# A graph network with segment sums on one core: row marks of the sums in one VectorE pass with two pointers, receivers' row marks on ScalarE

## The chip, the cores and the metric

The kernel runs on one core of one Trainium2 chip. The metric is the device time of one execution in microseconds; the median of the runs counts. One execution was also profiled, and all rows below come from that one.

## The reference

Four graph layers are applied one after another to `x` (50000 nodes, 64 features, float32), each added to its input and followed by a layer norm. There are 50000 edges (`src`, `dst`), sorted by `dst`, each with a weight. The part that the change touches belongs to the first layer, an attention in which every edge weight goes through a softmax over the edges with the same target and one with the same source:

```python
def segment_softmax(v, idx, num_segments):
    m = jax.ops.segment_max(v, idx, num_segments=num_segments)
    ex = jnp.exp(v - m[idx])
    s = jax.ops.segment_sum(ex, idx, num_segments=num_segments)
    return ex / (s[idx] + 1e-16)
...
val_i = segment_softmax(val, dst, n)
val_j = segment_softmax(val, src, n)
e = val_i + val_j
alpha = segment_softmax(e.astype(jnp.float32), src, n)
msg = alpha[:, None] * x[src]
out = jax.ops.segment_sum(msg, dst, num_segments=n)
return jax.nn.relu(out)
```

The sources are not sorted, so a sum by source is a scatter-add into 50000 places. The kernel also needs the number of edges that each node receives (the histogram of `dst`).

## The kernel before

Nodes and edges lie as a table of 128 partitions by T = 392 columns. A node number is split into a row (0 to 127) and a column (0 to 391). A sum by source is made on TensorE: for one column of 128 edges, `hp` is a 128 by 128 matrix whose row of an edge is 1 at the row of its source, times that edge's value, and `hj` is 128 by 392, with a 1 at the column of its source. The product of the two, accumulated in PSUM over all 392 columns (`pa`), is the table of sums. The histogram is the same with 16-bit marks of the receivers, `dp` and `dj`, into `ph`.

The phase is `sums_and_isolated_rows`, and it runs twice. In its first call (`first` is true) it sums the exponentials `exj` of the edges and makes the histogram; in its second it sums the second softmax's exponentials, which lie in `meta`, and has no histogram. Each call goes over NG = 56 groups of G = 7 columns. Per group:

- GpSimd issues seven indirect gathers of the table values into `gv` (L831). It waits for nothing but a bound that is far away, and `gv` holds all 392 columns.
- VectorE (`differences`, L1056 or L1058 to L1064) makes `dif` from `gv`, and ScalarE (`exps`, L923) its exponential.
- VectorE makes all seven row marks in one `tensor_tensor` of 896 elements, `oneh` (`row_marks`, L1069). ScalarE multiplies them by the exponentials, seven Copy activations with a scale pointer (`scaled`, L933), into `hp`.
- VectorE makes the seven column marks `hj` (`column_marks`, L1083), each a `tensor_scalar` of 392 elements with one pointer.
- In the first call alone, VectorE makes `dp` in one `tensor_tensor` of 896 elements (L1074) and `dj` in seven `tensor_scalar` (L1076), both in `receiver_marks`.
- TensorE runs `histogram` (L850, first call alone) and then `scatter` (L844).

Beside it the rows of nodes without edges are put through the later layers, since these need nothing from edges: 24 such steps in the first call, 32 in the second, spread over the 56 groups. A group that has such a step is called a tick here, a group without one a plain group. In a tick VectorE has eight more passes of 448 elements, TensorE transposes and small products, and ScalarE their evictions. Each engine's order in a group is written out by hand in a loop over `i`. What matters of it, for the step `n` that belongs to group `i`:

- VectorE: `centre(n)`, `rows_out(n-2)`, `differences(i)`, `row_marks(i)`, `variance1(n)`, `column_marks(i)`, `first_rows(n)`, `receiver_marks(i)`, `second_rows(n-1)` (L1101), `variance2(n-1)` (L1105).
- ScalarE: `squares1(n)`, `rows5(n-2)`, `exps(i)`, `deviation1(n)`, `turned2(n-2)`, `hidden(n-1)` (L952), `scaled(i)`, `rows3(n-2)` (L983), `rows2(n-1)` (L958), `squares2(n-1)` (L962), `turned1(n)`, `deviation2(n-1)`.
- TensorE: `back_turn(n-2)` (L881), `front_hidden(n-1)` (L865), `back_project(n-2)` (L889), `front_out(n-1)` (L873), `front_turn(n)` (L858), then `histogram(i)` and `scatter(i)`.

So at the end of a tick `second_rows` on VectorE adds what `rows2` on ScalarE has evicted of the product `op` that `front_out` made on TensorE. `hp`, `hj`, `dp` and `dj` have two buffers each.

Of the kernel before, what the change touches and what calls it, by code (L numbers as in the profile page):

```python
# [20 lines left out]
ALU = mybir.AluOpType  # L21
ACT = mybir.ActivationFunctionType
AX = mybir.AxisListType
F32 = mybir.dt.float32
I32 = mybir.dt.int32
F16 = mybir.dt.float16

P = 128
# [6 lines left out]
G = 7  # L35
T = 392
NG = T // G
# [33 lines left out]
def build(nc, x, src, dst, ef, ew, W1, b1, W2, b2, Ws, bs, Wr, br, aw, ab, gamma, beta, out):  # L71
    ctx = ExitStack()
    with ctx:
# [6 lines left out]
        def sb(name, shape, dt=F32, c=ctx):  # L80
            return c.enter_context(nc.sbuf_tensor(fresh(name), shape, dt))
# [16 lines left out]
        meta = meta_all[:, 0:T, :]  # L98
# [583 lines left out]
        def sums_and_isolated_rows(first, n0, n1):  # L682
# [15 lines left out]
            with ExitStack() as c1:  # L698
# [6 lines left out]
                gv = sb("gv", [P, T], F32, c1)  # L705
                dif = sb("dif", [P, G], F32, c1)
                zero = sb("zero", [P, P], F32, c1)
                one = sb("oneh", [P, G, P], F32, c1)
                hp = sb("hp", [P, 2, G, P], F32, c1)
                hj = sb("hj", [P, 2, G, T], F32, c1)  # L710
                if first:
                    jh = sb("jh", [P, T], F16, c1)
                    zh = sb("zh", [P, P], F16, c1)
                    dp = sb("dp", [P, 2, G, P], F16, c1)
                    dj = sb("dj", [P, 2, G, T], F16, c1)
                else:
                    low = sb("low", [P, P], F32, c1)
                    pidx = sb("pidx", [P, 1], F32, c1)
                    cum = sb("cum", [P, T], F32, c1)
                    ed = sb("ed", [P, 2, T], F32, c1)  # L720
                    eq_i = sb("eqi", [P, 2, T], I32, c1)
                    eq_f = sb("eqf", [P, 2, T], F32, c1)
                    er = sb("er", [P, 2, T], F32, c1)
                    ef_ = sb("efx", [P, 2, T], F32, c1)
# [24 lines left out]
                def cols(g):  # L749
                    return slice(g * G, (g + 1) * G)  # L750
# [16 lines left out]
                with nc.Block() as block:  # L767
# [66 lines left out]
                    def _(pe):  # L834
# [10 lines left out]
                            last.then_inc(s_mm, 1)  # L845

                        def histogram(g):
                            pe.wait_ge(s_mark, g + 1)
                            for t in range(G):
                                last = nc.tensor.matmul(ph[:, 0:T], dp[:, g % 2, t, :], dj[:, g % 2, t, :], start=False, stop=False)  # L850
                            last.then_inc(s_count, 1)
# [64 lines left out]
                    def _(act):  # L916
# [6 lines left out]
                            A.activation(e, dif[:, :], ACT.Exp).then_inc(s_exp, 1)  # L923
                            act.drain()

                        def scaled(g):
                            act.wait_ge(s_oneh, g + 1)
                            if g >= 2:
                                act.wait_ge(s_mm, g - 1)
                            for t in range(G):  # L930
                                j = g * G + t
                                e = exj[:, j:j + 1] if first else meta[:, j, ALPHA:ALPHA + 1]
                                last = A.activation(hp[:, g % 2, t, :], one[:, t, :], ACT.Copy, scale=e)  # L933
                            last.then_inc(s_hp, 1)

                        def squares1(n):
                            act.wait_ge(s_cen, n + 1)
# [47 lines left out]
                        for i in range(NG + 2):  # L985
                            n = tick.get(i, -1)
                            if 0 <= n < NN:
                                squares1(n)
                            if n >= 2:
                                rows5(n - 2)  # L990
                            if i < NG:
                                exps(i)
                            if 0 <= n < NN:
                                deviation1(n)
                            if n >= 2:
                                turned2(n - 2)
                            if 0 <= n - 1 < NN:
                                hidden(n - 1)
                            if i < NG:
                                scaled(i)  # L1000
                            if n >= 2:
                                rows3(n - 2)
                            if 0 <= n - 1 < NN:
                                rows2(n - 1)
                                squares2(n - 1)
                            if 0 <= n < NN:
                                turned1(n)
                            if 0 <= n - 1 < NN:
                                deviation2(n - 1)

                    @block.vector
                    def _(dve):
# [51 lines left out]
                            V.tensor_tensor(dif[:, :], dif[:, :], vi[:, cols(g)], ALU.add).then_inc(s_dif, 1)  # L1064

                        def row_marks(g):
                            if g:
                                dve.wait_ge(s_hp, g)
                            V.tensor_tensor(one[:, :, :], iota_p[:, :].unsqueeze(1).broadcast_to([P, G, P]), skey[:, cols(g), 1:2].broadcast_to([P, G, P]), ALU.is_equal).then_inc(s_oneh, 1)  # L1069

                        def receiver_marks(g):
                            if g >= 2:
                                dve.wait_ge(s_count, g - 1)
                            V.tensor_tensor(dp[:, g % 2, :, :], iota_p[:, :].unsqueeze(1).broadcast_to([P, G, P]), dkey[:, cols(g), 0:1].broadcast_to([P, G, P]), ALU.is_equal)  # L1074
                            for t in range(G):
                                last = V.tensor_scalar(dj[:, g % 2, t, :], jh[:, :], dkey[:, g * G + t, 1:2], None, ALU.is_equal)  # L1076
                            last.then_inc(s_mark, 1)

                        def column_marks(g):
                            if g >= 2:  # L1080
                                dve.wait_ge(s_mm, g - 1)
                            for t in range(G):
                                last = V.tensor_scalar(hj[:, g % 2, t, :], iota_j[:, :], skey[:, g * G + t, 2:3], None, ALU.is_equal)  # L1083
                            last.then_inc(s_hj, 1)
# [68 lines left out]
                        for i in range(NG + 2):  # L1153
                            n = tick.get(i, -1)
                            if 0 <= n < NN:
                                centre(n)
                            if n >= 2:
                                rows_out(n - 2)
                            if i < NG:
                                differences(i)  # L1160
                                row_marks(i)
                            if 0 <= n < NN:
                                variance1(n)
                            if i < NG:
                                column_marks(i)
                            if 0 <= n < NN:
                                first_rows(n)
                            if i < NG and first:
                                receiver_marks(i)
                            if 0 <= n - 1 < NN:  # L1170
                                second_rows(n - 1)
                                variance2(n - 1)
                            if i == 1 and not first:
                                row_numbers()
                            dve.drain()
# [1619 lines left out]
```

## Time and profile before

| | |
|---|---|
| time, median of 3 runs | 5526.43 us (5515.55 to 5526.81) |
| profiled execution | 5493.74 us, span 5491.6 us |
| busy share over the span: PE, DVE, ACT, POOL | 49%, 64%, 49%, 68% |
| mean granted TensorE clock over the span | 0.651 of full speed |
| first call of the phase, in the span | about 687 to 1281 us |
| second call | about 1287 to 1867 us |

PE is TensorE, PEld its weight load, DVE VectorE, ACT ScalarE, POOL GpSimd, SP the engine that issues plain DMAs. A clock of 1.0 is the full 2.4 GHz. Busy shares of the whole span say little here, since the change touches two stretches that make up about a fifth of it; what binds is to be read in these stretches.

### The profile page before, as it was taken

How to read it: one execution, taken by the hardware profiler on the slowest of the kernel's cores; microseconds unless marked ns; L12 is line 12 of the kernel's file. 1: busy time of each engine (PE TensorE's matmuls, PEld its weight loads, DVE VectorE, ACT ScalarE, POOL GpSimd, SP SyncE). 2: the span in 40 equal slices, each digit the busy share in tenths (PEclk: the TensorE clock that was granted, in tenths of full speed). 3: DMA queues.
4: the chain of work that ended last, by engine and by line, in shares of the span. 5: the costliest groups of instructions: out<-in, count | busy, mean ns of one | idle time of the engine just before them, and what ended most of it. 6: DMA issues, size and time to landing. Idle time of an engine off the chain costs nothing. (4 is left out here: it accounts for less than half of the span.)

```text
span 5491.6 us, 51831 instructions
## 1 busy us (share of the span) xinstructions
PE 2697.3 (49%) x11690; PEld 1876.4 (34%) x11690; DVE 3516.0 (64%) x7665; ACT 2690.3 (49%) x7064; POOL 3731.4 (68%) x3545
## 2 busy tenths in 40 slices
PE   1888779997999512325888455502222122220000
PEld 1555445554666312323565354402221011110000
DVE  5999878885777535553333455467777677775544
ACT  2888644444666324444555455575444455551000
POOL 1777577774777267775776677588885676636776
PEclk9888889997998756655555555555555555555555
DMA  1444312222323474432333455464443344432222
GB/s 56 137 140 141 101 51 72 69 65 62 101 95 95 176 233 104 96 95 85 106 103 96 106 128 129 110 213 119 109 113 96 116 142 139 139 123 72 74 74 71
DMA packets 589044, 597.68 MB, mean 109 GB/s; under 512 B 397982, under 2 KB 478269, under 8 KB 581584
## 3 DMA queue, kind: packets, MB, share of 16 engines
q1 hardware_dynamic: 475616, 490.61, 28.1%
q0 software_dynamic: 113136, 103.92, 9.4%
q8 instruction: 93, 1.52, 0.1%
q14 instruction: 199, 1.63, 0.1%
HBM read 270.84 MB, written 323.46 MB: 108 GB/s over the span
## 5 line engine op out<-in xcount | busy, mean ns | idle before, releaser
L1619 POOL DMA_INDIRECT gx<-rows,meta x392 | 521.5, 1330 | 122.7 <-issue 119.3
L844 PE MATMUL pa<-hj,hp 128*128 128x392 f32 x1568 | 568.6, 517 | 37.5 <-DVE hj L1083 37.4
L2473 POOL DMA_INDIRECT gx<-rows,meta x392 | 414.0, 1056 | 201.2 <-issue 110.7
L831 POOL DMA_INDIRECT gv<-tab_m,meta x392 | 427.6, 1091 | 161.2 <-issue 119.2
L1339 POOL DMA_INDIRECT xo<-x_rows,meta x392 | 398.9, 1018 | 193.4 <-issue 119.2
L831 POOL DMA_INDIRECT gv<-tab_s,meta x392 | 415.1, 1059 | 119.7 <-issue 119.7
L530 POOL DMA_INDIRECT xg<-in_x_dram,meta x392 | 399.2, 1018 | 137.9 <-issue 109.5
L2691 POOL DMA_INDIRECT gx<-rows,idx x392 | 391.6, 999 | 136.5 <-issue 123.1
L2218 POOL DMA_INDIRECT gx<-rows,meta x392 | 381.2, 972 | 140.1 <-issue 119.2
L1991 POOL DMA_INDIRECT gx<-rows,meta x392 | 374.0, 954 | 131.9 <-issue 119.3
L2484 PE MATMUL bnp<-hq,meta 128*1 128x128 f32 x784 | 171.8, 411 | 499.3 <-ACT hq L2532 499.3
L844 PEld LDWEIGHTS pa<-hj,hp 128*128 128x128 f32 x1568 | 311.2, 203 | 261.0 <-DVE hj L1083 52.1
L550 PE MATMUL pt<-hj,hp 128*128 128x392 f32 x784 | 342.2, 599 | 5.2 <-DVE tbl L639 5.2
L1350 PE MATMUL bnp<-xi,iso 128*1 128x64 f32 x784 | 86.5, 307 | 463.5 <-ACT hh L1375 463.5
L2089 DVE SCALAR_TENSOR_TENSOR acc<-acc,meta,gx 128x64 f32<-128x64 f32 x392 | 111.9, 286 | 311.9 <-DMA gx<-rows,meta 285.3
L2484 PEld LDWEIGHTS bnp<-hq,meta 128*1 128x1 f32 x784 | 90.8, 121 | 580.4 <-ACT hq L2532 521.7
L1083 DVE TENSOR_SCALAR hj<-iota_j,skey 128x392 f32<-128x392 f32 x784 | 276.4, 422 | 0.0
L1206 ACT ACTIVATE sq<-y 128x448 f32<-128x448 f32 x56 | 32.3, 576 | 436.4 <-DVE y L1202 436.4
L639 DVE TENSOR_TENSOR tbl<-tbl,pt 128x392 f32<-128x392 f32 x392 | 219.9, 561 | 38.5 <-PE pt L550 5.2
L2235 PE MATMUL pj<-wsr,xT 65*128 65x128 f32 x786 | 188.7, 433 | 103.4 <-ACT xT L2282 103.4
L1350 PEld LDWEIGHTS bnp<-xi,iso 128*1 128x1 f32 x784 | 78.6, 122 | 469.9 <-ACT hh L1375 469.9
L550 PEld LDWEIGHTS pt<-hj,hp 128*128 128x128 f32 x784 | 178.4, 234 | 137.2 <-issue 54.9
(544 smaller groups left out, 8506.9 us busy)
## 6 DMA issues: line engine op xcount, KB each, us to landing
sums<-acc SPq DMA_DIRECT2D x49, 1024.0 KB, 4.0
rows<-o SPq DMA_DIRECT2D x168, 224.0 KB, 2.1
srow<-srcT_d SPq DMA_DIRECT2D x56, 448.0 KB, 4.4
erow<-encT_d SPq DMA_DIRECT2D x56, 448.0 KB, 5.2
rows<-o SPq DMA_DIRECT2D x56, 448.0 KB, 3.6
lx<-rows SPq DMA_DIRECT2D x112, 224.0 KB, 2.9
gx<-rows,meta POOLq DMA_INDIRECT x1568, 2.8
sums<-acc SPq DMA_DIRECT2D x112, 224.0 KB, 2.4
```

The costliest lines, as they stand in the source:

```text
L530: pool.indirect_dma_start(out=xg[:, c % 4, j - c * G, :], out_offset=None, in_=x, in_offset=bass.IndirectOffsetOnAxis(ap=meta[:, j, DIDX:D ...
L550: last = nc.tensor.matmul(pt[:, t, 0:T], hp[:, g % 2, t, :], hj[:, g % 2, t, :], start=True, stop=True)
L831: pool.indirect_dma_start(out=gv[:, j:j + 1], out_offset=None, in_=tab_m if first else tab_s, in_offset=bass.IndirectOffsetOnAxis(ap=meta[ ...
L844: last = nc.tensor.matmul(pa[:, 0:T], hp[:, g % 2, t, :], hj[:, g % 2, t, :], start=False, stop=False)
L1083: last = V.tensor_scalar(hj[:, g % 2, t, :], iota_j[:, :], skey[:, g * G + t, 2:3], None, ALU.is_equal)
L1339: pool.indirect_dma_start(out=xo[:, c % 3, j - c * GW, :], out_offset=None, in_=x_rows, in_offset=bass.IndirectOffsetOnAxis(ap=meta[:, j, ...
L1619: pool.indirect_dma_start(out=gx[:, g % NB, t, :], out_offset=None, in_=T3s, in_offset=bass.IndirectOffsetOnAxis(ap=meta[:, j, SROW:SROW + ...
L1991: pool.indirect_dma_start(out=gx[:, c % NB, t, :], out_offset=None, in_=T1, in_offset=bass.IndirectOffsetOnAxis(ap=meta[:, c * G + t, SROW ...
L2218: pool.indirect_dma_start(out=gx[:, c % NB, t, :], out_offset=None, in_=T2, in_offset=bass.IndirectOffsetOnAxis(ap=meta[:, c * G + t, SROW ...
L2473: pool.indirect_dma_start(out=gx[:, c % NB, t, :], out_offset=None, in_=T4, in_offset=bass.IndirectOffsetOnAxis(ap=meta[:, c * GW + t, SRO ...
L2484: last = nc.tensor.matmul(bnp[0:1, 0:2 * D], meta[:, g * GW + t, MEND:MEND + 1], hq[:, g % 2, t, :], start=False, stop=False)
L2691: pool.indirect_dma_start(out=gx[:, k, t, :], out_offset=None, in_=T5, in_offset=bass.IndirectOffsetOnAxis(ap=idx[:, k, t:t + 1], axis=0)) ...
```

## The change

- The tile `oneh` and ScalarE's `scaled` are gone. VectorE's `row_marks(g)` now writes `hp` itself: per column one `tensor_scalar` of 128 elements with two pointers (is equal to the row of the source, times the exponential), in float32, seven to a group. It waits for the exponentials of its own group (`s_exp`), and it moves behind `column_marks`.
- In the first call `dp` is made by ScalarE, in a new `receiver_marks`: seven activations Abs of (row minus index) into a 16-bit tile `far`, a drain, one Relu of 1 minus that over 896 elements, and a drain. It stands where `scaled` stood. What is left on VectorE, the seven passes of `dj`, is now `receiver_columns`.
- TensorE's `histogram` waits for both.
- In the second call ScalarE has nothing in the place of `scaled`.

```diff
                         def histogram(g):
+                            pe.wait_ge(s_oneh, g + 1)
                             pe.wait_ge(s_mark, g + 1)
...
-                        def scaled(g):
-                            act.wait_ge(s_oneh, g + 1)
+                        def receiver_marks(g):
+                            for t in range(G):
+                                A.activation(far[:, t, :], iota_p[:, :], ACT.Abs, bias=dkey[:, g * G + t, 0:1], scale=-1.0)
                             if g >= 2:
-                                act.wait_ge(s_mm, g - 1)
-                            for t in range(G):
-                                j = g * G + t
-                                e = exj[:, j:j + 1] if first else meta[:, j, ALPHA:ALPHA + 1]
-                                last = A.activation(hp[:, g % 2, t, :], one[:, t, :], ACT.Copy, scale=e)
-                            last.then_inc(s_hp, 1)
+                                act.wait_ge(s_count, g - 1)
+                            act.drain()
+                            A.activation(dp[:, g % 2, :, :], far[:, :, :], ACT.Relu, bias=ones[:, 0:1], scale=-1.0).then_inc(s_oneh, 1)
+                            act.drain()
...
-                            if i < NG:
-                                scaled(i)
+                            if i < NG and first:
+                                receiver_marks(i)
...
                         def row_marks(g):
-                            if g:
-                                dve.wait_ge(s_hp, g)
-                            V.tensor_tensor(one[:, :, :], iota_p[:, :].unsqueeze(1).broadcast_to([P, G, P]), skey[:, cols(g), 1:2].broadcast_to([P, G, P]), ALU.is_equal).then_inc(s_oneh, 1)
-
-                        def receiver_marks(g):
+                            dve.wait_ge(s_exp, g + 1)
+                            for t in range(G):
+                                j = g * G + t
+                                e = exj[:, j:j + 1] if first else meta[:, j, ALPHA:ALPHA + 1]
+                                last = V.tensor_scalar(hp[:, g % 2, t, :], iota_p[:, :], skey[:, j, 1:2], e, ALU.is_equal, ALU.mult)
+                            last.then_inc(s_hp, 1)
+
+                        def receiver_columns(g):
                             if g >= 2:
                                 dve.wait_ge(s_count, g - 1)
-                            V.tensor_tensor(dp[:, g % 2, :, :], iota_p[:, :].unsqueeze(1).broadcast_to([P, G, P]), dkey[:, cols(g), 0:1].broadcast_to([P, G, P]), ALU.is_equal)
...
                             if i < NG:
                                 differences(i)
-                                row_marks(i)
...
                             if i < NG:
                                 column_marks(i)
+                                row_marks(i)
...
                             if i < NG and first:
-                                receiver_marks(i)
+                                receiver_columns(i)
```

## Rows read from the trace of the kernel before

**Rows 1.** Busy time by stretch: PE, PEld, DVE, ACT, POOL; clock; DMA share.
```profile
687.00:1281.00 594.00, 520.45 (x2286) 331.21 (x2286) 480.01 (x1180) 280.76 (x761) 427.46 (x392) 0.92 0.22 66
1287.00:1867.00 580.00, 528.35 (x2262) 349.49 (x2262) 414.61 (x985) 336.40 (x865) 415.12 (x392) 0.88 0.28 90
```

**Rows 2.** Timeline at the last gather and last difference of either call.
```profile
1232.73 0.94 POOL L831 DMA_INDIRECT gv<-tab_m,meta  x1 [0.30 <-issue]
...
1246.81 0.16 DVE L1056 TENSOR_TENSOR dif<-wt,gv 128x7 f32<-128x7 f32 x1
...
1820.70 0.94 POOL L831 DMA_INDIRECT gv<-tab_s,meta  x1 [0.30 <-issue]
...
1836.66 0.16 DVE L1058 TENSOR_SCALAR dif<-gv 128x7 f32<-128x7 f32 x1
```

**Rows 3.** Waits in the first call: total us, times, longest.
```profile
DVE y L1101 <- ACT o L958: 62.9, 24, 8.8
...
DVE dif L1056 <- DMA gv<-tab_m,meta: 11.3, 6, 2.9
...
ACT o L958 <- PE op L873: 6.6, 8, 1.5
```

**Rows 4.** Waits in the second call.
```profile
DVE y L1101 <- ACT o L958: 99.0, 32, 7.3
...
ACT o L958 <- PE op L873: 9.1, 12, 1.3
```

**Rows 5.** Timeline, first call: a tick's end and the plain group after it.
```profile
953.95 2.14 ACT L933 ACTIVATE hp<-oneh,exj 128x128 f32<-128x128 f32 x7
...
954.55 1.73 PE L873 MATMUL op<-w2c,hT 128*128 128x64 f32 x14
955.99 0.52 ACT L983 ACTIVATE o<-pj 128x448 f32<-128x448 f32 x1
...
956.42 0.52 ACT L958 ACTIVATE o<-op 128x448 f32<-128x448 f32 x1
...
956.98 0.62 DVE L1101 TENSOR_TENSOR y<-op,x1b 128x448 f32<-128x448 f32 x1 [2.10 <-ACT o L958]
...
959.11 1.08 DVE L1069 TENSOR_TENSOR oneh<-iota_p,skey 128x896 f32<-128x896 f32 x1
...
960.11 2.42 DVE L1083 TENSOR_SCALAR hj<-iota_j,skey 128x392 f32<-128x392 f32 x7
...
962.45 1.07 DVE L1074 TENSOR_TENSOR dp<-iota_p,dkey 128x896 f16<-128x896 f32 x1
963.45 1.95 DVE L1076 TENSOR_SCALAR dj<-jh,dkey 128x392 f16<-128x392 f16 x7
```

**Rows 6.** Timeline of VectorE around the short passes nearest in kind.
```profile
52.10 0.67 DVE L294 TENSOR_SCALAR dg<-ident,cc 128x128 f32<-128x128 f32 x3
...
1320.47 0.36 DVE L1141 TENSOR_SCALAR ed<-ed 128x392 f32<-128x392 f32 x1
1320.75 0.34 DVE L1142 TENSOR_SCALAR iso<-cnt 128x392 f32<-128x392 f32 x1
```

**Rows 7.** Timeline of ScalarE in the phase before: Abs, Relu, what follows.
```profile
408.40 2.15 ACT L572 ACTIVATE ad<-srow,skey 128x128 f32<-128x128 f32 x7
410.69 1.04 ACT L578 ACTIVATE eq<-ad,ones 128x896 f32<-128x896 f32 x1
411.64 2.14 ACT L582 ACTIVATE hd<-iota_p,skey 128x128 f32<-128x128 f32 x7
```

**Rows 8.** Timeline of VectorE in the second call, a plain group.
```profile
1543.78 1.09 DVE L1069 TENSOR_TENSOR oneh<-iota_p,skey 128x896 f32<-128x896 f32 x1
1544.78 2.42 DVE L1083 TENSOR_SCALAR hj<-iota_j,skey 128x392 f32<-128x392 f32 x7
```

**Rows 9.** Timeline, first call: two gathers, beside a long and beside short passes.
```profile
911.49 1.41 POOL L831 DMA_INDIRECT gv<-tab_m,meta  x1 [0.31 <-issue]
...
913.21 1.03 POOL L831 DMA_INDIRECT gv<-tab_m,meta  x1 [0.30 <-issue]
```

More of the change, by code:

```diff
@@ L707, in sums_and_isolated_rows @@
                 zero = sb("zero", [P, P], F32, c1)
-                one = sb("oneh", [P, G, P], F32, c1)
                 hp = sb("hp", [P, 2, G, P], F32, c1)
@@ L713, in sums_and_isolated_rows @@
                     zh = sb("zh", [P, P], F16, c1)
+                    far = sb("far", [P, G, P], F16, c1)
                     dp = sb("dp", [P, 2, G, P], F16, c1)
```

## The prediction

> **What bounds the kernel now.** I read the busy times by stretch first, because the page's shares are means over many phases. In neither call is an engine full: TensorE works 520 of 594 us and 528 of 580, VectorE 480 and 415, ScalarE 281 and 336 [rows 1]. So an order of waits sets the end, and the question is whose.
>
> GpSimd's gathers could be it, since they run straight through both calls. But its last gather of the first call ends at 1233.67 and the difference of that group starts at 1246.81, 13.1 us later; in the second call it is 1821.64 against 1836.66, 15.0 us [rows 2]. At the first group the difference followed its gathers at once. VectorE thus falls behind over 56 groups, and the end is VectorE's, with what it waits for. The chance to gain from faster gathers is confined to the groups in which it waits for them: 6 waits, 11.3 us, in the first call [rows 3], all of them in the first ten groups.
>
> What VectorE waits for is `second_rows` in the ticks: 62.9 us in 24 waits [rows 3] and 99.0 us in 32 [rows 4]. Its own work in a tick is therefore covered, by 2.6 and 3.1 us on the average, and only what delays o (L958) counts. In plain groups there is no such wait: what VectorE does there counts in full. That is the frame: **ticks are priced by the chain to o, plain groups by VectorE's passes**.
>
> The chain at a tick's end in the first call: `scaled` on ScalarE from 953.95, L983 at 955.99, L958 at 956.42, VectorE's y at 956.98. TensorE's op ended at 956.28 [rows 5]. So o started 0.14 us behind op, because ScalarE came from `scaled`. In 8 of 24 ticks it was TensorE that ScalarE waited for, 6.6 us in all [rows 3]; in the second call 12 of 32 [rows 4].
>
> **VectorE's change.** `oneh` costs 1.00 us from its start to the next pass (959.11 to 960.11), `dp` 1.00 too (962.45 to 963.45) [rows 5]. Seven short passes come in. Three passes of 128 float32 elements with one pointer took 0.67 us; with some 0.08 off for the overlapping tail (seven of `hj` last 2.42 but free the engine after 2.34) that is 0.197 each. The price of a pointer shows in 392 elements: 0.334 a pass with one (2.34 by 7) and 0.28 with none [rows 5, 6], so 0.054. The second pointer costs between nothing and that: 0.197 to 0.251. I take 0.22, or 1.55 us a group. If two pointers cost the pass its speed of two elements at a time, the 128 elements take at most a seventh of the 1.00 us of 896, 0.14 instead of half of it, so 0.32, or 2.24 us a group. Below 0.197 no row goes.
>
> The Trainium skill (VectorE: DVE Perf Modes, section on the TRN2 errata) says that each instruction pays a fixed cost, so that many small tiles pay it many times: a rule against this change. Its cycle table would give 122 cycles, an estimate of 0.13 us a pass and 0.89 us a group, and with it the change would be some 11 us faster than the kernel before; the page adds itself that the measured fixed part is larger, and the row with 0.197 agrees with that.
>
> Plain group, first call: -1.00 - 1.00 + 1.55 = **-0.45**; second call: -1.00 + 1.55 = **+0.55**. `row_marks` now waits for the exponential, but it stands behind `hj`, 2.3 us after the difference, and ScalarE needs half a microsecond: nothing. TensorE in the second call gets `hp` later than it got `hj`, with the same +0.55, so the next tick's chain starts together with VectorE's own; not counted twice.
>
> **ScalarE's change in the first call.** The same pattern runs in the phase before: Abs from 408.40, Relu from 410.69 to 411.73 [rows 7], and with the second drain the next pass starts some 3.4 us after the first Abs. `scaled` held ScalarE for 2.04 (953.95 to 955.99) [rows 5]. That is +1.36 us straight on the chain: behind it are queued L983, L958, the y of VectorE, and by it the whole next group. In the 8 ticks with slack, the 6.6 us come off: 24 x 1.36 - 6.6 = 26.0 us. In plain groups ScalarE is idle enough, and `dp` comes before `dj` ends: nothing.
>
> **The sum.** First call: 26.0 less the 1.3 us of ticks in the early groups that wait for gathers anyway; less 0.45 x 26 plain groups behind them = 11.7; less some 3 us because these early groups get their gathers sooner (below): **+10**. Second call: 0.55 x 22 plain groups (24 less the two that wait for gathers) = +12.1; each of the 20 ticks in which ScalarE came late to o gains the 0.14 us less the 0.05 a direct hand-over needs, 1.8: **+10**. To check the plain group there: 1.00 from `oneh` to `hj` again [rows 8]. Together +20 us on 5493.7 of the profiled execution, 5514. That execution lies 33 us under the median of the runs; on the median it is **5547**. The bounds: 0.197 a pass gives -0.62 and +0.38, in sum +6 and +7 or so, **+12**; 0.32 gives +0.24 and +1.24, +29 and +25, **+54**. A change of 0.2%, 11 us, is what a measurement of this kernel can tell from none.
>
> **What else moves.** A gather beside `oneh` takes 1.41 us, beside the short passes of `hj` 1.03, and the shortest 0.94 [rows 9, 2]. It started at 911.49, some 0.6 us before `oneh` ended, and stretched by nearly that. With gathers 1.25 to 1.4 us apart, a pass of 1.08 us costs GpSimd on the average about 0.35: some 39 us for the 112 passes that go from the first call, 20 for the 56 of the second, less about 4 for the new short passes. GpSimd ends each call sooner, and VectorE cannot follow, being 13 and 15 us behind already.
>
> **Rivals.**
> - A, the forecast: +20, own range +12 to +30. **0.55.**
> - B, ScalarE's longer pass is hidden. VectorE idles 2.1 us before y [rows 5]; if what it waits for there were TensorE's product, with ScalarE done well before, the 1.36 would vanish in that slack. First call then -11.7 - 3 = -15, second +10: **-5**, 5521, no change. Against it: in 16 of 24 ticks op was ready before ScalarE [rows 3]. It decides where the slack per tick is above 1.36. **0.15.**
> - C, two pointers cost the speed: **+54**, 5580. For it: no row has two. Against: a pointer alone did not cost it in `hj`. **0.12.**
> - D, GpSimd sets the pace, the faster case: its place is the start of each group's difference; it decides where that comes under 1.5 us behind the last gather, which now is so in about 8 of 112 groups. If the lag were of GpSimd's making throughout, -35 and -16, with half of A's costs still showing: -51 + 20 = **-31**, 5495. The Trainium skill (SBUF — State Buffer, section Who interferes with whom) says that a VectorE pass with two SBUF inputs contends with a GpSimd instruction that reads SBUF; by that rule, the trace agrees, the gathers are held as in rows 9. What speaks against D is the lag [rows 2]. **0.08.**
> - E, TensorE's clock. It is granted 0.92 and 0.88 in the two calls [rows 1]. Longer waits of TensorE could lower it, and ticks in which op comes late are those of the 12 and 8 [rows 3, 4], at 0.8 us each: 6.6 by 8. As many again, 20 of them in each call, of which the first's hide behind ScalarE: +16 on top of A, **+36**, 5562. **0.10.**
>
> **The numbers.** Range 5514 to 5580: from below B's value to C's, with D and the upper tail of C left out. The likeliest one's own range is 5539 to 5557. Slower by over 0.2%: most of A (0.47 of 0.55), C and E, 0.69. Same: B and the rest of A, 0.22. Faster: D and a margin, 0.09.
>
> **What would show it.** In the profile after: `hp` on VectorE, seven in about 1.6 us; in the ticks of the first call L983 starts 3.4 us behind the first Abs instead of 2.04 behind the first Copy, and VectorE's wait for o grows from 62.9 by about 24 x (1.36 + 0.45), to near 100; in the second call it falls from 99.0 by about 0.55 a tick; the lag of the last difference behind the last gather grows from 13.1 to 50 or 60 us in the first call and from 15.0 to about 40 in the second; gathers shorter in the mean (427 us busy to about 395). The prediction is wrong if that lag does not grow, if VectorE's passes are far from 0.22, or if o in the first call is still released by TensorE.

## The result, and the profile after

The changed kernel takes 5582.02 us (5571.45 to 5590.95) where the kernel before takes 5522.07: a ratio of **1.011** (95% interval 1.0095 to 1.0125), +60 us. I had forecast slower by 20 us, with a range that ended at 5580. The direction was right, the size three times too small.

In this section a call's length is read from fixed instructions: the first from 687 us to VectorE's copy of `pa` (L1178 before), the second from there to its last read of `pa` (L1181 before). Before they are 593.5 and 586.2 us, after 623.5 and 626.8. So the first call lost 30 us and the second 41 in the profiled executions, and what lies behind them is 22 us longer; but that rest varied by 24 us over the 17 profiled kernels (3625 to 3649), though their code there was the same, so it is not shown to be the change's. One profiled execution gives a call's length only within some microseconds: the unchanged first call is 593.5 us here and 600.3 in e2 below, the unchanged second one 585.4 to 587.3 in seven kernels.

Busy time by stretch, changed kernel (columns as in [rows 1]):

```profile
687.00:1311.00 624.00, 534.05 (x2286) 334.49 (x2286) 463.42 (x1460) 340.79 (x817) 438.00 (x392) 0.91 0.21 63
1317.00:1938.00 621.00, 544.66 (x2262) 357.23 (x2262) 457.15 (x1321) 225.32 (x473) 392.72 (x392) 0.86 0.26 84
```

VectorE is busier by 42 us in the second call and less busy in the first; TensorE has the same instructions and is busier by 14 and 16 us, at a granted clock of 0.91 and 0.86 instead of 0.92 and 0.88. GpSimd, which I expected at about 395 us in the first call, went up from 427 to 438.

What is waited for, first call, changed kernel (answers to [rows 3]):

```profile
DVE y L1103 <- ACT o L958: 106.0, 24, 8.8
...
PE ph L851 <- DVE dj L1078: 68.8, 25, 7.0
...
DVE dif L1056 <- DMA gv<-tab_m,meta: 15.0, 7, 4.0
...
ACT o L958 <- PE op L874: 1.2, 1, 1.2
```

and second call (answers to [rows 4]):

```profile
DVE y L1103 <- ACT o L958: 99.0, 30, 7.2
...
PE pa L844 <- DVE hp L1071: 63.2, 24, 11.3
...
ACT o L958 <- PE op L874: 46.4, 32, 2.4
```

The first call is as forecast here: VectorE waits 106 us for o, not 62.9, and ScalarE now waits for TensorE's op once in 24 ticks. In the second call the wait stayed at 99.0 where I had it fall. TensorE's wait ahead of the marks grew in both, to 68.8 and 63.2 us. The same two waits in the kernel before, first and second call:

```profile
PE ph L850 <- DVE dj L1076: 56.6, 30, 7.2
...
PE pa L844 <- DVE hj L1083: 37.4, 16, 10.4
```

Where a tick's time goes, from the timeline of every tick: T0 is the start of a tick on VectorE (its L1038), which is the end of the last marks. hT is ScalarE's `hidden`, y VectorE's `second_rows`. The first two columns are means over 22 ticks in each call that have one or two plain groups ahead of them; a long tick is one that the second column counts:

| | T0 to end of hT | of these over 0.75 us longer than the shortest | hT to y | y to next T0, one plain group |
|---|---|---|---|---|
| before, first | 9.57 | 3 | 3.17 | 8.46 |
| after, first | 10.33 | 12 | 4.29 | 8.13 |
| before, second | 8.50 | 2 | 3.31 | 6.46 |
| after, second | 9.38 | 13 | 3.42 | 7.33 |

In the first call: 22 x 1.12 = +25 (ScalarE), 15 x 0.33 and 7 x 0.89 = -11 (VectorE), 22 x 0.76 = **+17**. In the second: 22 x 0.87 = +19 (VectorE), 22 x 0.11 = +2, 22 x 0.88 = **+19**. The two bold ones make 36 us, and no pass of VectorE or ScalarE that got longer explains them. They sit between T0 and hT, where TensorE runs the last marks' products, a transpose and the hidden product. Two of these stretches in the changed kernel's first call, TensorE alone (the first ends with hT at 961.26, the second at 984.84):

```profile
951.82 1.32 PE L851 MATMUL ph<-dj,dp 128*128 128x392 f16 x7 [0.45 <-DVE dj L1078]
952.98 4.77 PE L844 MATMUL pa<-hj,hp 128*128 128x392 f32 x14
...
957.59 0.93 PE L882 MATMUL tps<-ident,x 128*64 128x128 f32 x7
...
973.71 2.07 PE L851 MATMUL ph<-dj,dp 128*128 128x392 f16 x7 [3.31 <-DVE dj L1078]
975.57 5.75 PE L844 MATMUL pa<-hj,hp 128*128 128x392 f32 x14
...
981.17 0.93 PE L882 MATMUL tps<-ident,x 128*64 128x128 f32 x7
```

and three microseconds of each, all engines (clock is the third number from the end):

```profile
952.00:955.00 3.00, 3.00 (x14) 1.82 (x13) 2.93 (x7) 1.31 (x4) 2.36 (x3) 1.00 0.02 0
974.00:977.00 3.00, 3.00 (x10) 1.65 (x8) 2.93 (x8) 1.41 (x4) 2.39 (x3) 0.52 0.02 0
```

Behind a wait of 0.45 us TensorE had its full 2.4 GHz; behind one of 3.31 it had the lower level, 1.2 GHz, for the first of its products, and the same work took 1.7 us longer. The wait does not always bring it: with one of 3.2 to 3.3 us the stretch was 9.5 in three ticks and 10.8 to 11.2 in seven. The other five long ticks of the first call stand behind two plain groups: there the lower clock fell in the marks' products of the first of the two groups, and TensorE came to the last marks so much later (10.9 us).

The lower clock is not new, though; what moved is its place. I count where the granted clock fell to the lower level, leaving out the first 73 and 60 us of the two calls, where the groups start up, and the last 10. Before, it fell 12 times in the first call and 22 in the second, but only 3 and 2 of these in the marks' products; the others fell mostly in the products of a tick, `op` above all. After, it fell 19 and 27 times, 12 and 13 of them in the marks' products, and all but one of these 25 within 1.3 us of the end of a wait: 3.1 to 3.3 us long in the first call, 2.5 to 2.8 in the second. These counts stand for every run in the last two columns below.

VectorE's passes, changed kernel, a plain group of the first call:

```profile
948.13 1.87 DVE L1071 TENSOR_SCALAR hp<-iota_p,skey,exj 128x128 f32<-128x128 f32 x7
...
949.92 1.76 DVE L1078 TENSOR_SCALAR dj<-jh,dkey 128x392 f16<-128x392 f16 x7
```

Seven two-pointer passes hold it for 1.79 us, 0.256 each. ScalarE's marks, in a tick:

```profile
961.15 2.14 ACT L929 ACTIVATE far<-iota_p,dkey 128x128 f16<-128x128 f32 x7
...
963.37 1.04 ACT L933 ACTIVATE dp<-far,ones 128x896 f16<-128x896 f16 x1
...
964.54 0.54 ACT L983 ACTIVATE o<-pj 128x448 f32<-128x448 f32 x1
...
964.98 0.54 ACT L958 ACTIVATE o<-op 128x448 f32<-128x448 f32 x1
```

From the first Abs to L983 it is 3.39 us, against 2.04 in [rows 5].

### The profile page after: what moved, and what is told of

The parts are those of the page before. It is cut to its first block and busy times, and to the rows that moved or that the text cites. A ratio compares the mean times of both kernels' runs of the same rounds, so it can differ in the third digit from the quotient of the medians.

```text
span 5584.6 us, 52171 instructions
## 1 busy us (share of the span) xinstructions
PE 2727.4 (49%) x11690; PEld 1885.9 (34%) x11690; DVE 3543.3 (63%) x8281; ACT 2639.0 (47%) x6728; POOL 3740.7 (67%) x3545
## 5 line engine op out<-in xcount | busy, mean ns | idle before, releaser
L844 PE MATMUL pa<-hj,hp 128*128 128x392 f32 x1568 | 598.2, 538 | 63.2 <-DVE hp L1071 63.2
L1621 POOL DMA_INDIRECT gx<-rows,meta x392 | 533.0, 1360 | 123.4 <-issue 118.9
L2475 POOL DMA_INDIRECT gx<-rows,meta x392 | 413.9, 1056 | 201.2 <-issue 110.4
L2220 POOL DMA_INDIRECT gx<-rows,meta x392 | 381.6, 974 | 139.4 <-issue 119.2
L831 POOL DMA_INDIRECT gv<-tab_s,meta x392 | 392.7, 1002 | 119.7 <-issue 119.7
L1993 POOL DMA_INDIRECT gx<-rows,meta x392 | 384.4, 981 | 131.8 <-issue 119.2
L844 PEld LDWEIGHTS pa<-hj,hp 128*128 128x128 f32 x1568 | 325.5, 212 | 303.5 <-issue 139.5
```

The costliest lines, as they stand in the source:

```text
L831: pool.indirect_dma_start(out=gv[:, j:j + 1], out_offset=None, in_=tab_m if first else tab_s, in_offset=bass.IndirectOffsetOnAxis(ap=meta[ ...
L844: last = nc.tensor.matmul(pa[:, 0:T], hp[:, g % 2, t, :], hj[:, g % 2, t, :], start=False, stop=False)
L1621: pool.indirect_dma_start(out=gx[:, g % NB, t, :], out_offset=None, in_=T3s, in_offset=bass.IndirectOffsetOnAxis(ap=meta[:, j, SROW:SROW + ...
L1993: pool.indirect_dma_start(out=gx[:, c % NB, t, :], out_offset=None, in_=T1, in_offset=bass.IndirectOffsetOnAxis(ap=meta[:, c * G + t, SROW ...
L2220: pool.indirect_dma_start(out=gx[:, c % NB, t, :], out_offset=None, in_=T2, in_offset=bass.IndirectOffsetOnAxis(ap=meta[:, c * G + t, SROW ...
L2475: pool.indirect_dma_start(out=gx[:, c % NB, t, :], out_offset=None, in_=T4, in_offset=bass.IndirectOffsetOnAxis(ap=meta[:, c * GW + t, SRO ...
```

## The experiments

All ratios are to the kernel before, on the same chip and with the interval; lengths and counts are those of the profiled execution.

| run | ratio | 95% interval | first call | second call | clock fell in the marks' products, first | second |
|---|---|---|---|---|---|---|
| kernel before | 1 | | 593.5 | 586.2 | 3 | 2 |
| changed kernel | 1.011 | 1.0095 to 1.0125 | 623.5 | 626.8 | 12 | 13 |
| e1 first call only | 1.005 | 1.0033 to 1.0067 | 625.3 | 585.6 | 13 | 0 |
| e2 second call only | 1.0065 | 1.0049 to 1.0082 | 600.3 | 625.1 | 3 | 8 |
| e3 marks early | 1.0086 | 1.0066 to 1.0106 | 590.3 | 612.8 | 0 | 6 |
| e4 zero products | 1.0112 | 1.0091 to 1.0133 | 633.5 | 603.1 | 12 | 0 |
| e5 receivers' rows on VectorE | 1.0118 | 1.0099 to 1.0136 | 624.1 | 609.7 | 9 | 5 |
| e6 one pointer | 1.0059 | 1.0042 to 1.0076 | 606.7 | 598.1 | 8 | 5 |
| e7 float32 zero products | 1.0085 | 1.0064 to 1.0105 | 632.9 | 608.6 | 0 | 1 |
| e8 early, first call only, fill | 1.0027 | 1.0017 to 1.0038 | 604.7 | 590.7 | 0 | 0 |
| e9 fill only behind ticks | 1.0062 | 1.0046 to 1.0077 | 620.0 | 597.0 | 8 | 1 |
| e10 receivers' rows in idle time | 0.999 | 0.998 to 1.0 | 594.6 | 585.4 | 4 | 2 |
| e11 early, first call only | 0.9995 | 0.9986 to 1.0005 | 596.2 | 586.0 | 1 | 1 |
| e12 before, scatter first | 0.9989 | 0.998 to 0.9997 | 594.8 | 587.3 | 5 | 2 |
| e13 after, scatter first | 1.003 | 1.0018 to 1.0041 | 588.1 | 618.7 | 2 | 8 |
| e14 first call changed, scatter first | 0.9985 | 0.9976 to 0.9994 | 588.8 | 586.1 | 1 | 1 |
| e15 the same, marks early | 0.9998 | 0.9988 to 1.0007 | 599.6 | 585.6 | 0 | 1 |

**e1, e2: one call at a time.** `hp`, its order and the receivers' marks as in the changed kernel where `fused` holds, else as before (`row_marks_all` is the old pass of 896 elements; ScalarE's `scaled` comes back with it):

```diff
+fused = True if first else False     # e2: False if first else True
...
 if i < NG:
     differences(i)
+    if not fused:
+        row_marks_all(i)
...
 if i < NG:
     column_marks(i)
-    row_marks(i)
+    if fused:
+        row_marks(i)
```

> The change in the first call alone, the second call as before. Theory 1 (three causes add up: ScalarE's longer mark pass on the chain to o, VectorE's seven passes, and TensorE's clock falling in the wait ahead of histogram): +30 us over the kernel before, 1.005, with the second call's length back at 580 us. Rival (part of the loss comes from outside the two calls, by the 22 us by which the rest of the profiled span grew): about +50 us, with the phases behind still longer.

> The change in the second call alone, the first as before. Theory 1: +40 us over the kernel before, 1.007: 0.87 us for each of 22 plain groups is 19, the lower clock between the marks and hT another 19, first call back at 594 us. Rival (the second call's loss follows from a lower clock carried over from the first): +20 us, passes alone.

+0.5% and +0.65%, 28 and 36 us: together 64 where the change has 60, the same within the intervals. So the two calls' losses add up, and nothing is left for the rest of the program. Both of my expectations held, both rivals fell.

**e3, e11: ScalarE's marks ahead of its wait.** In e11 with the second call as before.

```diff
+if i < NG and first:
+    receiver_marks(i)
 if n >= 2:
     turned2(n - 2)
...
-if i < NG and first:
-    receiver_marks(i)
```

> ScalarE's receivers' marks moved ahead of its wait for TensorE's transpose (turned2), where it idles 3.6 us a tick. Theory 1: hT to y falls from 4.29 back to about 2.85 us, 24 ticks, -34 us at most against the changed kernel, and since TensorE then waits less ahead of histogram, some of the 17 us of low clock in the first call comes back: first call 580 to 590 us instead of 624, whole kernel +15 to +30 over before. Rival (the clock has nothing to do with that wait): hT to y falls, but half of the ticks still need 11 us from the marks to hT; first call near 595 us.

> First call changed, with the receivers' marks ahead of ScalarE's wait for the transpose, second call as before, no added products. Theory 1: first call 588 to 592 us as in the run with the marks early, second 580: -2 to -6 us against the kernel before. Rival (the added products of the run with the fill were not what made that one slower): again +13 us.

The place of one pass was worth about 30 us: the ratio fell from 1.005 (e1) to 0.9995 (e11), and the first call from 625.3 to 596.2. e3's 590.3 flatters it: that execution was the fastest of four by 19 us, and by the medians e3 is 47 us over the kernel before, where I had 15 to 30, and only 13 better than the changed kernel. hT to y fell to 3.0 us where one plain group stands ahead, and in these 15 ticks none had the long stretch to hT any more (in e3 2 of the other 7). In the whole first call the clock fell in the marks' products not once in e3 and once in e11, instead of 12 times, which is what the rival of e3 denied. e11 is no different from the kernel before: its first call came out at 596.2, not 588 to 592, with 6 of the 7 ticks behind two plain groups long, 4 of them at the full clock throughout. So with ScalarE off the chain the first call of the change is as long as before, and no gain is shown.

**e4, e7, e9: products by zero in TensorE's wait**, which add nothing to the sums.

```diff
+if i < NG and i > 1 and n < 0:     # e9: and i - 1 in tick
+    for _ in range(5 if first else 1):     # e7: 3 and 1; e9: 2 and 1
+        if first:     # e7, e9: always the float32 one below
+            nc.tensor.matmul(ph[:, 0:T], zh[:, :], jh[:, :], start=False, stop=False)
+        else:
+            nc.tensor.matmul(pa[:, 0:T], zero[:, :], iota_j[:, :], start=False, stop=False)
 if i < NG:
     if first:
         histogram(i)
     scatter(i)
```

> The changed kernel with products by zero (five of 16 bit in the first call, one of float32 in the second) on TensorE ahead of its wait for the marks in plain groups; they add nothing to the sums. Theory 1 (the wait lowers the clock): from the marks to hT 9.5 us in nearly all ticks of the first call and 8.4 in the second, instead of 11 and 10.1 in half of them; -30 us against the changed kernel, so +30 over before. Rival (the clock falls for another reason, or the fill is too short): no gain, or up to +5 us for the added work.

> As the run with zero products in TensorE's wait, but the five of 16 bit in the first call are three of float32 (2 us of its wait of 3.3), one in the second call as there. Theory 1: the second call again about 24 us shorter than in the changed kernel; in the first call now too nearly all ticks at 9.5 us from the marks to hT, -15 us: whole kernel +20 to +30 over before. Rival (the first call's low clock has another cause than the wait, as the five products of 16 bit did not help): first call 624 us or more, whole kernel +36.

> The changed kernel with float32 products by zero on TensorE only in the plain group right behind a tick (two in the first call, one in the second), where its wait is the longest. In the run with three in every plain group TensorE was itself late in the second of two plain groups. Theory 1 (the wait ahead of the marks lowers the clock): first call 605 to 612 us (the 17 us of low clock gone, the 25 of ScalarE's pass left), second 600 to 605: +25 to +35 over before. Rival (the first call's low clock has another cause): first call 620 to 630 us, +45.

e9, where the fill stands in the second call, TensorE alone:

```profile
1564.22 0.82 PE L907 MATMUL pa<-iota_j,zero 128*128 128x392 f32 x2
1564.90 4.85 PE L844 MATMUL pa<-hj,hp 128*128 128x392 f32 x14
```

In the second call one product of 0.7 us is enough. The same code without fill ran in five profiled kernels (changed, e2, e3, e5, e13): 627, 625, 613, 610 and 619 us, with 13, 8, 6, 5 and 8 long stretches of 22, as often as the clock fell in the marks' products. With fill: 603, 609 and 597, with 0, 1 and 1. Added work made the call shorter, 16 us between the means, and what is left, +17 over before, is near the 19 of VectorE's passes. So in the second call the lower clock behind the marks' wait follows from that wait, which the change made longer. The changed kernel itself, with 13, is the worst of the five.

In the first call the time did not come back. Five 16-bit products left 2.4 us of wait and 12 falls in the marks' products; two of float32 left 2.0 us and 8 falls. Three of float32 took all 12 away, and yet the call was 9 us longer than in the changed kernel: the added products made TensorE late itself (11.4 us to hT in the mean behind two plain groups), and the clock now fell 14 times in `op` instead of 6. So the filled wait clears the marks here too, but nothing isolates what that is worth. The wait's length alone does not decide: of the kernel before none of the six ticks with a wait of 2.6 us ahead of them was long, of e4 all eight with one of 2.4. e4 and e7 made the first call slower, against my expectation, and e9's first call missed its 605 to 612, though the whole kernel came out at +34 us, inside its range.

**e5: ScalarE without marks.** `dp` in one VectorE pass again.

```diff
 def histogram(g):
-    pe.wait_ge(s_oneh, g + 1)
...
 def receiver_columns(g):
...
+    V.tensor_tensor(dp[:, g % 2, :, :], iota_p..., dkey..., ALU.is_equal)
...
-if i < NG and first:
-    receiver_marks(i)
```

> One part of the change undone: the receivers' row marks are VectorE's single pass of 896 elements again, and ScalarE makes no marks in either call; the sums keep the two-pointer passes. Theory 1: in the first call hT to y falls from 4.29 to about 2.9 us a tick (-1.4 us), each plain group gains 1.0 us (29 of them), and the clock stays as low as in the changed kernel's second call: the first call about as long as in the changed kernel, 615 to 630 us, whole kernel +50 to +65 over before. Rival (ScalarE's pass is the main loss of the first call): first call near 600 us.

As expected, 624.1: hT to y back at 3.0 where one plain group stands ahead, y to T0 up by 1.0 a plain group (9.14), and the clock still fell 9 times in the marks' products. Taking the receivers' row marks from VectorE and giving them to ScalarE in this place is an even trade: 1.0 us of each plain group against 1.36 of each tick. The two-pointer passes alone, as here, already leave the first call at 624; the other half of the change was not run alone in its place.

**e6: the price of the second pointer.** The sums leave out the exponential as a factor.

```diff
-V.tensor_scalar(hp[...], iota_p[:, :], skey[:, j, 1:2], e, ALU.is_equal, ALU.mult)
+V.tensor_scalar(hp[...], iota_p[:, :], skey[:, j, 1:2], 1.0, ALU.is_equal, ALU.mult)
```

> The changed kernel with the constant 1.0 in the place of the second pointer, so that the sums leave out the exponential as a factor. Theory 1: a pass falls from 0.26 to about 0.20 us from start to start, 0.4 us a group; that counts in plain groups, about 48 of them: -18 us, and since TensorE waits that much less, part of the low clock's 36 us with it: -20 to -40 against the changed kernel. Rival (the second pointer costs nothing, the 0.26 are contention with GpSimd): no change of the pass and of the time.

VectorE in e6:

```profile
942.80 1.45 DVE L1070 TENSOR_SCALAR hp<-iota_p,skey 128x128 f32<-128x128 f32 x7
944.17 1.70 DVE L1077 TENSOR_SCALAR dj<-jh,dkey 128x392 f16<-128x392 f16 x7
```

1.37 us for seven, 0.196 each: the price worked out from `dg` in [rows 6], 0.197. The second pointer costs 0.06, about as much as the first. The passes shorten 0.4 us a group, some 18 us in all; the ratio fell by 0.5%, 28 us, as expected. What the other 10 are is not shown: the clock fell in the marks' products 8 and 5 times instead of 12 and 13, but e3 and e5 had 6 and 5 in the second call with the passes unchanged.

**e8**: e11 with a fill of two and one. The lines are those of e3 and e7, with the second call as before.

> First call changed, with the receivers' marks ahead of ScalarE's wait for the transpose; second call as before; on TensorE two float32 products by zero in the first call and one in the second ahead of the wait for the marks of plain groups. Theory 1: first call 580 to 590 us, second 572 to 580: -5 to -15 us against the kernel before. Rival (the added products cost what they save): within 3 us of the kernel before.

A miss: slower by 0.27%, beyond its rival too. The clock fell in no marks' product of either call, and it fell oftener in a tick's products, 20 and 24 times. In both calls TensorE came to the marks late (T0 to hT 9.9 us behind one plain group and 8.85 in the mean, instead of 9.5 and 8.4). My reading is that without ScalarE's delay, or without the longer passes, the waits are too short for the fill.

**e10: receivers' marks where ScalarE idles**, everything else as before (VectorE's pass of `dp` is gone, and `histogram` waits for ScalarE's).

```diff
 if i < NG:
     scaled(i)
+if first and i < NG and n < 0:
+    receiver_rows(i)
+    if i + 1 < NG and i + 1 in tick:
+        receiver_rows(i + 1)
```

> The kernel before, with one edit: the receivers' row marks of the first call leave VectorE for ScalarE, in places where it idles (behind the scaling of plain groups, and for a tick's group in the plain group ahead of it), with nothing added in a tick ahead of o. Sums by source as before. Theory 1 (plain groups are VectorE's, ticks the chain's): each of some 26 plain groups loses 1.0 us, 0.5 of it perhaps lost again where ScalarE's two passes are late: first call 565 to 585 us instead of 594, -10 to -26 us against before. Rival (VectorE's time saved becomes a wait for ScalarE or for TensorE): no difference.

What is waited for in its first call:

```profile
PE ph L853 <- ACT dp L945: 61.3, 26, 7.5
...
DVE va L1103 <- ACT sq L950: 39.0, 21, 2.3
```

Each plain group is 1.1 us shorter on VectorE (y to T0 7.35), and each tick longer to hT, by 1.3 us behind one plain group and 2.2 behind two: `dp` and the squares come late behind ScalarE's two passes. The rival won; the saving became a wait for ScalarE.

**e12 to e15: scatter ahead of histogram.**

```diff
 if i < NG:
+    scatter(i)
     if first:
         histogram(i)
-    scatter(i)
```

> The kernel before with one edit on TensorE: in each group of the first call scatter runs ahead of histogram, so it starts when hj and hp are there, some 3 us before dj ends, and only the histogram is left when the next tick begins. Theory 1 (a tick's length is TensorE's chain from the last marks to o): from the marks to hT 7 us or less instead of 9.4; VectorE's wait for o, 62.9 us, mostly gone; the first call then follows GpSimd's gathers, 1.5 us behind instead of 13: 580 to 584 us instead of 594, -10 to -14 us for the kernel. Rival (the wait for o is ScalarE's and stays): no difference.

> The changed kernel with the same edit on TensorE: its wait ahead of the marks in plain groups falls from 3.3 to about 1.5 us and the chain from the marks to hT by about 2 us. Theory 1 (the length of that wait brings the low clock, and ScalarE's 1.36 us a tick is then covered): no ticks at a low clock between the marks and hT in the first call; first call 585 to 595 us instead of 624, whole kernel +30 us over before (the second call's 40, less the first's gain). Rival (the low clock comes from the first call's total load): half of the ticks still 1.4 to 1.7 us longer than the rest.

> First call changed with scatter ahead of histogram, second call as before. Theory 1: 588 us in the first call as in the run with both calls changed, 586 in the second: -5 us against the kernel before. Rival (a gain in one call is lost in the other through the clock): no difference.

> As the run beside it, with ScalarE's receivers' marks ahead of its wait for the transpose. Theory 1: its 1.36 us a tick is off the chain, and what is left is GpSimd's pace and VectorE's passes: first call 578 to 585 us, -8 to -15 us against the kernel before. Rival (with TensorE's chain shorter by the reordering, ScalarE's pass is on the chain again, now ahead of hT): first call 588 or more.

e12, waits of its first call:

```profile
DVE dif L1056 <- DMA gv<-tab_m,meta: 60.1, 43, 3.1
...
DVE y L1101 <- ACT o L958: 18.2, 13, 10.4
```

The wait for o fell from 62.9 to 18.2 us, and the wait for gathers rose from 11.3 to 60.1: the profiled call is as long as before. TensorE's chain and GpSimd's pace lay within a few microseconds of one another, and the gathers themselves took 441 us where they had taken 428. The ratio, 0.9989, is 6 us where I had 10 to 14.

e13: 588.1, which is 35 us less than the changed kernel's first call. The whole kernel is 17 us over the kernel before, where I had 30. The stretch to hT is 8.15 in the mean, with 3 ticks of 22 long, and VectorE waits 45 us for gathers. But this is mostly order, not clock: the stretches that are not long are themselves 7.95 where they were 9.49, and 22 times the difference is 34 us. In the marks' products the clock fell twice instead of 12 times, with the same work on TensorE, so e13's rival (total load) fell for these products. That the long stretches are gone with it is not shown: e14 has the same code in its first call and is as long (588.8), and there 9 of 22 stretches are long, mostly by 0.8 to 1.3 us, and the granted clock of the call is 0.90, against 0.94 in e13 and 0.91 in the changed kernel (e13's line first):

```profile
687.00:1275.00 588.00, 512.45 (x2286) 326.32 (x2286) 467.82 (x1460) 342.31 (x817) 430.25 (x392) 0.94 0.22 67
...
687.00:1275.00 588.00, 533.83 (x2286) 342.37 (x2286) 463.52 (x1457) 340.93 (x816) 434.36 (x391) 0.90 0.22 67
```

In e14 the clock fell once in the marks' products and 9 times in `op`. One such fall, with TensorE busy for 15 us ahead of it:

```profile
844.00:859.00 15.00, 14.93 (x62) 8.61 (x60) 14.35 (x48) 7.02 (x16) 12.26 (x10) 1.00 0.17 48
860.00:866.00 6.00, 6.00 (x24) 4.91 (x24) 3.61 (x13) 5.04 (x12) 4.48 (x6) 0.50 0.36 118
```

So a wait is not what all of the lower clock follows, and in the first call it is open how much of the time the clock costs in itself.

e14 is faster than the kernel before by 0.15% (interval 0.06 to 0.24) and than the changed one by 1.2%. This does not speak for the two-pointer passes: the reordering alone, e12, has 0.11% (0.03 to 0.2), and the two can't be told apart. e15 lost e14's gain again (its rival won): with scatter first the transpose comes earlier, and ScalarE's pass, now ahead of it, is late for it (ScalarE waited 29.7 us for the transpose in e14, 4.0 in e15).

## Why the prediction was wrong

- **The frame held.** Ticks are priced by the chain to o, plain groups by VectorE; e3, e5, e6 and e11 moved the time by it. GpSimd did not set the pace: the difference of the last group lies 31.2 us behind the last gather in the first call and 77.0 in the second (13.1 and 15.0 in [rows 2]). I had 50 to 60 and about 40.
- **ScalarE's pass.** 1.36 us a tick: measured 1.35 from first mark to L983, 25 us over the call where I had 24.7. Rival B fell.
- **VectorE's passes.** 0.22 us was too low; it is 0.256 for the pass, at the upper bound of the likeliest case (0.251). That made the plain group of the second call +0.87 instead of +0.55: 19 us for 12. In the first call -0.33 to -0.44 came near the -0.45. Rival C fell at its price, 0.32 a pass. Its mechanism is not excluded: a second pointer at the 0.054 of the first gives 0.251, a second pointer that costs nothing itself but takes the two-element speed would give 0.27 by the same working (0.197 and 0.07), and 0.256 is only nearer to the one.
- **The early groups.** No gain where I had 3 us: the first y of the first call is at 744.12, before at 744.19.
- **The step that failed** is the one that put TensorE's longer wait at nothing: the sentence on the second call, that TensorE gets `hp` later and this is not counted twice, no such term at all in the first call, and with them rival E. I looked for a lower clock in the ticks' `op`, where it mostly showed before, priced as many more there at 0.8 us each and gave it 0.10. In its place the lower clock fell in the products right behind the marks' wait, 12 and 13 times instead of 3 and 2, at 1.4 to 1.7 us: 17 us in the first call and 19 in the second of the profiled execution, none of it hidden behind ScalarE, since this stretch lies ahead of hT. That the wait brings it is shown for the second call (e4, e7, e9: about 16 us back); in the first its place and size are measured, and its cause is in part open. The rows for it were there: two ticks of the second call and one of the first had a stretch to hT of 10.0 and 11.1 us instead of 8.35 and 9.42, with the marks no later. I had looked at ticks from the back, from o, and not from T0.
- **Gathers.** I had them at 395 us in the first call; they took 438. The forecast of the removed passes was right (their hold on gathers is gone), but 28 gathers took over 1.9 us instead, below. It is not seen to cost anything in this kernel, where VectorE ended 31 us behind; in e13 and e14, where VectorE waited 45 and 38 us for gathers, it may.
- The sum with what the runs showed: 25 - 11 + 17 = 31 in the first call, 19 + 2 + 19 = 40 in the second, less some microseconds by which the profiled execution's second call lies over the mean of its five. The runs have 60.

Open: why a wait of 3.3 us brings the lower clock in one tick and not in the next, and what brings it in `op` with no wait ahead. That e11's first call is 6 us longer than e3's is no more than the same code differs by elsewhere (593.5 and 600.3).

## What to carry to other kernels

When a change makes an engine ahead of TensorE slower, its own time may be only half the price, as in this profile's second call (19 us of 38): read what TensorE's wait becomes, and look at the stretch right behind that wait for ticks that already run longer than their like. A pass that is off the busy path can still stand in the order of a queue ahead of one that is on it; moving it ahead of two lines was worth about 30 us here. Before a gain is put down to the clock, look at the short stretches as well as at the long ones: in e13 the order of two groups of products made all of them shorter. And where two chains are within some microseconds (TensorE's order and GpSimd's gathers), a gain on one ends at the other.

## What the runs showed of the hardware

- Pointers of a VectorE `tensor_scalar` have a price each, read from start to start in float32: 0.28 and 0.334 us for 392 elements without and with one, 0.196 and 0.256 for 128 elements with one and with two.
- A gather's issue on GpSimd can be held by a stream of short VectorE passes without a gap, all through it:

```profile
970.02 1.94 DVE L1071 TENSOR_SCALAR hp<-iota_p,skey,exj 128x128 f32<-128x128 f32 x7
...
971.87 1.69 DVE L1078 TENSOR_SCALAR dj<-jh,dkey 128x392 f16<-128x392 f16 x7
972.14 2.25 POOL L831 DMA_INDIRECT gv<-tab_m,meta  x1 [0.31 <-issue]
```

It started 0.27 us behind the first of the seven 16-bit passes and ended 0.83 behind the last. In the changed kernel's first call 28 of 392 gathers took over 1.9 us, and each of them ended 0.12 or 0.82 us behind the last of the seven; before the change none did, the longest being 1.71, though `dj` was the same: then the 1.08 us pass of `dp` stood ahead of it.
- Products by zero can shorten a call: 0.7 us of them in each of 24 plain groups took 16 us off the second call (619 to 603 in the mean of five and of three profiled executions), and the clock fell in the marks' products 0 or 1 time instead of 5 to 13. In the first call they took the falls away as well (e7) and the call got longer.
- The lower clock does not need a wait: in e14 it fell at 859.6 us in `op`, after 15 us in which TensorE was busy for 14.93.
